# Last norm, feed-forward and quantised layer of a perceiver layer: three blocks made one, with the tokens in halves

## What was changed

One block takes the place of three. All weights are laid out on the host as the block uses them (the quantised layer's already transposed) and all their loads are issued at the block's start. Norm, row chain and wide rows are done for tokens 0 to 511 and then 512 to 1,023; signs are taken on VectorE with no transposes behind them. The squares of a wide row are summed by ScalarE's accumulator, and clipping and rounding of rows have fewer passes. The first half's wide rows stand between the second half's down projections in TensorE's order. The diff's core:

```diff
-def norm_phase(nc, tag, resid, ident, hi, lo, centre=True, second=None, channel_weight=None, rows=None):
...
-def swiglu_phase(nc, w, hi, lo, total, resid):
...
-def quantised_phase(nc, w1, b1, w2, b2, ident, resid, out):
...
+def feed_forward_phase(nc, w, ident, hi, lo, total, resid, out):
...
+        HALF, STEPS, PIECES = NT // 2, 2 * IC, 3
...
+        @block.sync
+            for k in range(PIECES):
+                sp.dma_start(piece(raw13, k), w["w13"][k]).then_inc(s[f"w13_loaded{k}"], 16)
+                if k == 0:
+                    sp.dma_start(shared[:], w["shared"]).then_inc(s["shared_loaded"], 16)
+            sp.dma_start(raw2[:].rearrange("p i n -> p (i n)"), w["w2"]).then_inc(s["w2_loaded"], 16)
+            sp.dma_start(raw_a[:], w["a"]).then_inc(s["a_loaded"], 16)
+            sp.dma_start(raw_b[:], w["b"]).then_inc(s["b_loaded"], 16)
...
+        @block.tensor
...
+            def down(n):
+                need(pe, "w2_ready", 1)
+                need(pe, "p_lo_ready", IC * (n // HALF + 1))
+                need(pe, "added", n - 1)
+                o = (n % HALF) * P
+                terms = [(x, y, c) for c in range(IC) for x, y in ((p_hi, w2_hi), (p_hi, w2_lo), (p_lo, w2_hi))]
+                for q, (x, y, c) in enumerate(terms):
+                    last = nc.tensor.matmul(down_bank(n), x[:, c, o:o + P], y[:, c, :], start=(q == 0), stop=(q == len(terms) - 1))
+                last.then_inc(s["down_done"], 1)
...
+            def hidden(n):
+                need(pe, "xt_ready", n // HALF + 1)
+                need(pe, "signed", 1)
+                need(pe, "h_used", n - 1)
+                if n == 0:
+                    need(pe, "size_read", 1)
+                if n == 1:
+                    need(pe, "prod_ready", STEPS - 1)
+                for a in range(2):
+                    for c in range(DCH):
+                        last = nc.tensor.matmul(hidden_bank(n)[:, a, :], xt[:, n, c, :], sign_a[:, c, a * 512:(a + 1) * 512], start=(c == 0), stop=(c == DCH - 1))
+                last.then_inc(s["h_done"], 1)
...
+            turn(0)
+            turn(1)
+            for k in range(IC + 1):
+                up(k)
+            for n in range(HALF):
+                down(n)
+            up(IC + 1)
+            mean_sizes()
+            for k in range(IC + 2, STEPS):
+                up(k)
+            turn_rows(0)
+            hidden(0)
+            hidden(1)
+            down(4)
+            hidden(2)
+            down(5)
+            hidden(3)
+            down(6)
+            down(7)
+            turn_hidden(0)
+            turn_hidden(1)
+            project_down(0)
+            turn_rows(1)
+            project_down(1)
+            turn_hidden(2)
+            hidden(4)
+            turn_hidden(3)
+            project_down(2)
+            hidden(5)
+            project_down(3)
+            hidden(6)
+            hidden(7)
+            turn_hidden(4)
+            for n in range(HALF, NT):
+                if n + 1 < NT:
+                    turn_hidden(n + 1)
+                project_down(n)
+        @block.scalar
...
+            def rows_whole(half):
+                need(act, "clipped", half + 1)
+                need(act, "rows_turned", half)
+                nc.scalar.activation(x_q[:], rows[:, tiles(half), :], ACT.Copy, bias=-MAGIC).then_inc(s["x_q_ready"], 1)
+            def hidden(n):
+                need(act, "h_used", n + 1)
+                need(act, "scaled_ready", 2 * (n - HALF + 1))
+                nc.scalar.activation(act_h[:, n % HALF], h[:, n % 2], ACT.Gelu).then_inc(s["act_ready"], 1)
+                need(act, "act_ready", n + 1)
+                nc.scalar.activation(junk, act_h[:, n % HALF], ACT.Square, accum_out=s2[:, 1, n:n + 1]).then_inc(s["sq_ready"], 1)
+            def hidden_whole(n):
+                need(act, "scaled_ready", 2 * (n + 1))
+                need(act, "h_turned", n - 1)
+                nc.scalar.activation(h_q[:, n % 2], scaled[:, n % 2], ACT.Copy, bias=-MAGIC).then_inc(s["h_q_ready"], 1)
...
+            square(0)
+            square(1)
+            root(0)
+            root(1)
+            split(0)
+            need(act, "shared_loaded", 16)
+            for half in range(2):
+                for c in range(DCH):
+                    hi_copy(half, c)
+            split(1)
+            split(2)
+            silu(0)
+            need(act, "w2_loaded", 16)
+            nc.scalar.activation(w2_hi[:], raw2[:], ACT.Copy).then_inc(s["w2_hi_ready"], 1)
+            p_copy(0)
+            for k in range(1, 8):
+                silu(k)
+                p_copy(k)
+            rows_square(0)
+            for k in range(8, 10):
+                silu(k)
+                p_copy(k)
+            rows_root(0, 0)
+            rows_root(0, 1)
+            silu(10)
+            p_copy(10)
+            silu(11)
+            p_copy(11)
+            rows_whole(0)
+            for n in range(HALF):
+                hidden(n)
+            hidden_root(0)
+            rows_square(1)
+            rows_root(1, 0)
+            hidden_whole(0)
+            rows_root(1, 1)
+            hidden_whole(1)
+            turned_copy(0)
+            rows_whole(1)
+            turned_copy(1)
+            hidden_whole(2)
+            hidden_whole(3)
+            turned_copy(2)
+            hidden(4)
+            turned_copy(3)
+            hidden(5)
+            hidden(6)
+            hidden(7)
+            hidden_root(1)
+            for n in range(HALF, NT + 1):
+                if n < NT:
+                    hidden_whole(n)
+                if n > HALF:
+                    turned_copy(n - 1)
...
+        @block.vector
...
+            def sizes_of(k):
+                need(dve, ("a_loaded", "b_loaded")[k], 16)
+                nc.vector.tensor_reduce(sizes[:, k:k + 1], (raw_a, raw_b)[k][:], AX_X, ALU.add, apply_absolute_value=True).then_inc(s["sizes_ready"], 1)
+            def signs(k):
+                raw, sign = ((raw_a, sign_a), (raw_b, sign_b))[k]
+                need(dve, "sizes_ready", k + 1)
+                negative = sqs[:].rearrange("p n d -> p (n d)")
+                need(dve, "signed", k)
+                need(dve, "root_ready", 2)
+                run(nc.vector.tensor_scalar(negative, raw[:], 0.0, None, ALU.is_lt))
+                nc.vector.scalar_tensor_tensor(out=sign[:].rearrange("p c n -> p (c n)"), in0=raw[:], scalar=0.0, in1=negative,
+                                               op0=ALU.is_gt, op1=ALU.subtract).then_inc(s["signed"], 1)
...
+            def rows_scale(half):
+                t = tiles(half)
+                need(dve, "q_root2", half + 1)
+                run(nc.vector.reciprocal(st[:, 8, t], st[:, 6, t]))
+                run(nc.vector.scalar_tensor_tensor(out=st[:, 8, t], in0=st[:, 8, t], scalar=D ** -0.5, in1=st[:, 4, t], op0=ALU.mult, op1=ALU.mult))
+                run(nc.vector.tensor_tensor(st[:, 7, t], st[:, 7, t], st[:, 8, t], ALU.mult))
+                run(nc.vector.tensor_scalar(st[:, 7, t], st[:, 7, t], 1e-5, None, ALU.max))
+                run(nc.vector.reciprocal(st[:, 9, t], st[:, 7, t]))
+                run(nc.vector.scalar_tensor_tensor(out=st[:, 9, t], in0=st[:, 9, t], scalar=127.0, in1=st[:, 8, t], op0=ALU.mult, op1=ALU.mult))
+                run(nc.vector.tensor_scalar(st[:, 7, t], st[:, 7, t], size[:, 0:1], None, ALU.mult))
+                for n in range(half * HALF, (half + 1) * HALF):
+                    run(nc.vector.tensor_scalar(rows[:, n, :], rows[:, n, :], st[:, 9, n:n + 1], -128.0, ALU.mult, ALU.max))
+                nc.vector.tensor_scalar(rows[:, t, :], rows[:, t, :], 127.0, MAGIC, ALU.min, ALU.add).then_inc(s["clipped"], 1)
...
+            def quantise(n):
+                need(dve, "h_q_ready", n - 1)
+                nc.vector.tensor_scalar(scaled[:, n % 2], act_h[:, n % HALF], s2[:, 6, n:n + 1], -128.0, ALU.mult, ALU.max).then_inc(s["scaled_ready"], 1)
+                need(dve, "scaled_ready", 2 * n + 1)
+                nc.vector.tensor_scalar(scaled[:, n % 2], scaled[:, n % 2], 127.0, MAGIC, ALU.min, ALU.add).then_inc(s["scaled_ready"], 1)
...
+            variance(0)
+            variance(1)
+            normalise(0)
+            normalise(1)
+            split(0)
+            for half in range(2):
+                for c in range(DCH):
+                    lo_rest(half, c)
+            split(1)
+            split(2)
+            product(0)
+            need(dve, "w2_hi_ready", 1)
+            nc.vector.tensor_tensor(w2_lo[:], raw2[:], w2_hi[:], ALU.subtract).then_inc(s["w2_ready"], 1)
+            p_rest(0)
+            for k in range(1, IC + 1):
+                product(k)
+                if k == 2:
+                    sizes_of(0)
+                if k == 4:
+                    signs(0)
+                if k < IC:
+                    p_rest(k)
+            sizes_of(1)
+            add(0)
+            add(1)
+            signs(1)
+            add(2)
+            add(3)
+            p_rest(6)
```

(266 more changed lines are left out.)

374 lines of the change are left out of this document (106 added, 268 removed).

## What the kernel has to compute

```python
def rmsnorm(x, w, eps=1e-5):
    return x * jax.lax.rsqrt(jnp.mean(x * x, axis=-1, keepdims=True) + eps) * w

# end of the delta part: h2 = x + o, W1 and W3 are 256 x 704, W2 is 704 x 256
ff = rmsnorm(h2, rms2_w)
out = h2 + jax.nn.silu(ff @ W1) * (ff @ W3) @ W2

def simple_rms_norm(x, dim):
    rms = jnp.sqrt(jnp.mean(x * x, axis=-1, keepdims=True) + 1e-6)
    return x / rms * dim ** (-0.5)

def activation_quant(x):
    scale = 127.0 / jnp.clip(jnp.max(jnp.abs(x), axis=-1, keepdims=True), 1e-5)
    return jnp.clip(jnp.round(x * scale), -128, 127) / scale

def bit_linear(x, w, b, dim_in):
    x_q = activation_quant(simple_rms_norm(x, dim_in))
    w_q = jnp.sign(w) * jnp.mean(jnp.abs(w))
    return jnp.einsum('bsd,od->bso', x_q, w_q) + b

h = bit_linear(x, w1, b1, 256)               # w1 is 1024 x 256
h = jax.nn.gelu(h, approximate=False)
return bit_linear(h, w2, b2, 1024)           # w2 is 256 x 1024

# the whole layer
x = x + xattn(_layernorm(x), ctx_512)
x = x + attn(_layernorm(x))
x = x + ffn(_layernorm(x))
```

## Where the time went without the edit

| What | us |
|---|---|
| Median of three runs | 1,788.53 (1,783.47 to 1,793.18) |
| The profiled execution's own time | 1,794.57 |
| Its span in the trace | 1,792.8 |
| TensorE busy | 1,509.0 (84%) |
| VectorE busy | 1,176.4 (66%) |
| ScalarE busy | 860.7 (48%) |
| GpSimd busy | 819.4 (46%) |

### Profiler output for the unedited kernel

One profiled execution on the slowest core, in us unless ns is written; L12 is line 12 of the kernel. 1 busy time (PEld: TensorE's weight loads), 2 busy tenths in 40 slices (PEclk: granted clock), 3 DMA queues, 4 the chain that ended last, 5 costly groups with the idle time before them and its releaser, 6 DMA issues. The chain is left out here.

```text
span 1792.8 us, 40763 instructions
## 1 busy us (share of the span) xinstructions
PE 1509.0 (84%) x17363; PEld 1246.2 (70%) x17364; DVE 1176.4 (66%) x1713; ACT 860.7 (48%) x1104; POOL 819.4 (46%) x944
## 2 busy tenths in 40 slices
PE   7589999999999998568899999898999989865834
PEld 6457777777777777447687878777787868764612
DVE  6567777777777762655677758586676858434397
ACT  4324555455545541435555556455555646323135
POOL 0147767876787661453443444454344544301010
PEclk9869999999999998679889989999889999876857
DMA  5232122212221100101111111111111111201010
GB/s 217 55 57 47 37 43 59 46 38 44 58 47 37 34 11 1 55 17 41 34 40 36 36 20 35 40 37 37 28 40 34 38 30 19 52 1 49 20 42 24
DMA packets 202993, 73.35 MB, mean 41 GB/s; under 512 B 184189, under 2 KB 193469, under 8 KB 201533
## 3 DMA queue, kind: packets, MB, share of 16 engines
q1 hardware_dynamic: 202812, 70.74, 16.9%
HBM read 43.18 MB, written 8.39 MB: 29 GB/s over the span
## 5 line engine op out<-in xcount | busy, mean ns | idle before, releaser
L893 DVE TENSOR_REDUCE a_chunk_max<-a_ps_r 128x1 f32<-128x402 f32 x512 | 288.6, 575 | 122.7 <-PE a_ps_r L712 111.0
L850 ACT ACTIVATE a_probs<-a_ps_s 128x1024 f32<-128x1024 f32 (+1 forms) x208 | 213.6, 1027 | 259.6 <-PE a_ps_s L740 248.4
L1919 DVE SCALAR_TENSOR_TENSOR d_conv<-d_pj,d_tap_cols,d_conv 128x504 f32<-128x504 f32 x336 | 244.1, 732 | 91.5 <-ACT d_conv L1714 83.1
L657 POOL TENSOR_TENSOR a_probs_lo<-a_probs 128x1024 bf16<-128x1024 f32 x128 | 241.0, 1893 | 69.1 <-ACT a_probs L850 68.7
L712 PE MATMUL a_ps_r<-a_k_both,a_q_twice 128*128 128x402 f32 x512 | 206.4, 405 | 27.5 <-DVE a_chunk_max L893 15.4
L739 PE MATMUL a_ps_s<-a_q_twice,a_k_both 128*128 128x512 f32 (+1 forms) x416 | 177.4, 426 | 0.0
L740 PE MATMUL a_ps_s<-a_q_max,a_k_hi 72*128 72x512 f32 (+1 forms) x416 | 165.9, 399 | 0.0
L756 PE MATMUL a_ps_acc<-a_v_hi,a_probs 128*128 128x65 bf16 (+1 forms) x1664 | 152.4, 195 | 0.1
L757 PE MATMUL a_ps_acc<-a_v_lo,a_probs 128*128 128x64 bf16 (+1 forms) x1664 | 150.2, 194 | 0.0
L712 PEld LDWEIGHTS a_ps_r<-a_k_both,a_q_twice 128*128 128x128 f32 x512 | 99.8, 195 | 64.4 <-DVE a_chunk_max L893 30.7
L756 PEld LDWEIGHTS a_ps_acc<-a_v_hi,a_probs 128*128 128x128 bf16 (+1 forms) x1664 | 112.1, 98 | 26.5 <-issue 11.1
(11 more groups left out here) (356 smaller groups left out, 3868.9 us busy)
## 6 DMA issues: line engine op xcount, KB each, us to landing
f_wts<-in_L_xattn_packed_dram SPq DMA_DIRECT2D x8, 1056.0 KB, 14.2
a_q_twice<-q_split SPq DMA_DIRECT2D x32, 256.0 KB, 5.9
a_k_hi<-a_k_both SPq DMA_DIRECT2D x16, 400.2 KB, 3.9
a_kv<-in_ctx_dram SPq DMA_DIRECT2D x16, 384.0 KB
a_q_max<-q_split SPq DMA_DIRECT2D x16, 256.0 KB, 3.4
d_raw_qk<-in_L_attn_qk_dram SPq DMA_DIRECT2D x16, 256.0 KB, 2.7
inv_back<-d_inv_both SPq DMA_DIRECT2D x16, 256.0 KB, 2.0
d_x_both<-inv_back SPq DMA_DIRECT2D x128, 32.0 KB, 2.1
```

The source lines that it names most:

```text
L657: nc.gpsimd.tensor_tensor(probs_lo[0:w, g % LO_RING, :], probs[0:w, g % RING, :], upper[0:w, g % RING, :], ALU.subtract).then_inc(s["lo_po ...
L850: nc.scalar.activation(probs[0:width(k), g % RING, :], ps_s[g % 2][0:width(k), :], ACT.Exp).then_inc(s["exp_done"], 1)
L893: nc.vector.tensor_reduce(chunk_max[:, rows, c:c + 1], bank[:, 0:MC], AX_X, ALU.max).then_inc(freed[u % 2], 1)
L1919: ins = nc.vector.scalar_tensor_tensor(out=dst, in0=src[:, :, 0:T - d], scalar=taps[:, col, TAPS - 1 - d:TAPS - d], in1=dst, op0=ALU.mult, ...
```

## Expected

VectorE was taken as the limit: 98 us of work plus 8 and about 8 of waits is 114, plus 25 for imperfect meshing is 139 instead of 182.8, 44 less: 1,745 us, range 1,729 to 1,763.

## Measured

Faster: a run takes 2.4% less time than it did.

The changed kernel takes 1,746.35 us (median of 4 runs, 1,744.58 to 1,748.78), the kernel before 1,790.12 (its three runs from above and one more): a ratio of 0.9756 with an interval of 0.973 to 0.9782, 43.8 us less. The prediction was 1,745.

What follows compares the result with a forecast made beforehand.

Steps and rivals of the forecast that it cites:

- VectorE's work falls from 110 to 98 us: Last 182.8 us: sums of squares (9.8 us) go to ScalarE, row passes merge (perhaps 5), doubled small operations return 3.
- The squares left as forecast: Wide hidden rows: the eight VectorE sums of squares, 9.8 us, become ScalarE accumulations.
- 3 against 5: VectorE's work: doubled small operations give back 3 us, against perhaps 5 us saved by merging separate row passes.
- 8 us idle at the start and 8 at the end: VectorE's waits in the touched part: 8 us at the start, about 8 of 11.5 in the last stretch; sum 114.
- 25 us for engines that do not mesh: Touched part: added to 114 us for ScalarE pacing wide rows, roots between functions and the second half's bare row chain.
- 11 us from early loads: Up projections: weights load during the norm, so the 13.7 us wait for split weights mostly goes; 11 us off.
- Signs run under the projections: Feed-forward stretch: signs, with mean sizes and the first half's row chain, run under up and down projections; no separate size.
- ScalarE paces each wide row: Wide rows: ScalarE's activation and square set the pace, the square alone 1,058 ns; part of the 25 us.
- Roots fall between other functions: ScalarE's order in the touched part: roots stand between other functions; part of the 25 us, no own size.
- The danger that the forecast named: Touched part: fixed orders stall TensorE, its clock drops, 58.00 us become 92, kernel 1,804 us; chance of slower 0.02.

## Afterwards

### Why the prediction was right, and where its terms were off

The prediction said that three stages that ran one after another would be laid under each other, that VectorE's work plus its unavoidable waits would set the length, 139 us for the touched part (from the end of the delta rule's output to the end of the kernel) instead of 182.8, and that the kernel would come to 1,745 us. It came to 1,746.35, with 141.2 us in the touched part.

The main cause is overlap: work that had stood alone now stands beside other engines' work. Of the 41.6 us that the touched part lost, VectorE's work is 9.2 and its waits are 32.4 (72.4 to 40.1). With four parts of the change undone at once the kernel took 1,775.85 us against 1,748.82 for the changed kernel and 1,790.31 for the kernel before in the same session, so these four parts are 27.0 of 41.5 us. With the first half's row chain and wide rows alone put behind the projections the touched part was 11.7 us longer, at unchanged busy times and clock; with the loads alone put behind the norm 8.5 us; with the eight sums of squares back on VectorE, the one part that is less work and not overlap, 5.5 us; with the sign passes alone behind the projections 2.0 us, which is hardly above the 1.65 us by which two traces of the changed kernel differ. So some 22 us are shown to be overlap and 5.5 to be less work. The remaining 15 us are placed by the traces and were not tried alone; part of them is likely neither, but padded matmuls and weights in smaller pieces.

Term by term:

- *VectorE's work falls from 110 to 98 us.* It fell to 101.1. The squares left as forecast (9.8 us less). Of the merged row passes nothing remained in the sum: five passes over all rows took 8.3 us, what replaces them on VectorE 4.2, but the rest of VectorE's operations, many of them now done once for each half, took 4.6 us more (110.4 less 9.8 less 4.1 is 96.5, and 101.1 were measured) where the forecast had set 3 against 5. Of the 4.6, 1.0 is in twelve splits of products that were not doubled (777 instead of 692 ns each).
- *8 us idle at the start and 8 at the end.* They were 4.1 (13.20 less 9.08) and 9.2 (16.60 less 7.44).
- *25 us for engines that do not mesh.* The waits between start and end were 26.8 (40.1 less 4.1 and 9.2), but mostly not where the forecast put them: in ScalarE's pace in the wide rows, in roots, and in the second half's row chain. VectorE's waits for roots come to 2.5 us (1.4, 0.8 and 0.3). In that row chain and the second half's wide rows VectorE waited for 7.5 us only (3.59 and 3.95); the other 19.2 lie in the four stretches of projections, and in three of these TensorE was busier than VectorE (20.45 against 18.80 us, 10.42 against 7.33, 16.38 against 12.08). So VectorE was not the only limit. The allowance carried the forecast, and its size was lucky.
- *11 us from early loads,* a term that stood beside the sum. The up projections start 12.9 us after the delta rule's output instead of 26.2: 13.3. With the loads late they start at 20.4, so 7.5 of the 13.3 are the early issue. Of the other 5.8, 3.9 lie between the start of the first weight split and the first matmul (6.3 us in before, 2.4 with the loads late), where the first of three pieces is split instead of two whole matrices.
- *Signs run under the projections.* They do, but not for free. The Trainium skill, "TensorE: Matmul & The Clock Gate", section "Architectural detail: the array is 16× 32×32, not 1× 128×128", says that VectorE's queue is strictly in order, and the trace agrees: the first down projection waited 2.2 us for a product half that stood behind a sign pass, and 0.2 us once the pass was moved.
- *ScalarE paces each wide row.* In the stretch where the first half's wide rows stand between down projections, TensorE was busiest (16.38 of 18.90 us, ScalarE 12.44). This step missed. In the second half's wide rows ScalarE was the busiest, but with 12.63 of 16.00 us not full (VectorE 12.05), and putting 9.0 us of sums back on VectorE cost 5.5.
- *Roots fall between other functions.* They do. The chain of waits of the changed kernel, in order of time (start, us, what), shows one:

```profile
1661.99 0.63 ACT s_p_hi L2332
1662.64 1.28 ACT L2341
1663.94 0.21 ACT q_st L2341
1664.17 0.19 DVE q_st L2504
```

The 1.28 us are a table load ahead of a root, and the row chain waits for it. The Trainium skill, "ScalarE: Activation LUTs", section "What ACT_TABLE_LOAD costs", gives 1,283 ns for the load, which the trace bears out, and another 1,380 ns to drain; here the load begins 0.02 us after the copy ahead of it ends and the root starts 0.02 us after the load, so no such drain is seen.

The danger that the forecast named, a TensorE that stalls until its clock falls, did not come: the mean granted clock in the touched part rose from 0.72 to 0.78. A short fall came in one of the two traces of the changed kernel, behind the 2.2 us wait at the first down projection, and cost 1.5 us.

### What to carry to other kernels

Where one engine is full in a stage and another in the next, count each engine's work over both stages: here VectorE's 110 us in 183 showed the room, and laying the stages under each other by halves returned more (waits down by 32 us) than the work that was taken away (9 us). A gain is tested by putting one piece back at a time and then all together; if the pieces add up, as 29.3 against 28.2 us here at equal clocks, they are separate. What is laid under a full engine is not free when it stands in an in-order queue ahead of that engine's next operand: a sign pass of 3.5 us on VectorE held TensorE up for 2.2.

### What the runs showed of the hardware that was not expected

A last chunk of 64 rows cost TensorE more here than one of 128. The kernel before multiplied W2's last 64 rows as 64; the changed one pads them with zeros. Matmuls of one down projection of before, in order of time (start, us, what):

```profile
1689.07 0.28 PE L2288 MATMUL s_down<-s_w_lo,s_p_hi 128*128 128x256 f32 x1
1689.19 0.28 PE L2288 MATMUL s_down<-s_w_hi,s_p_lo 128*128 128x256 f32 x1
1689.40 0.38 PE L2288 MATMUL s_down<-s_w_hi,s_p_hi 64*128 64x256 f32 x1
1689.62 0.28 PE L2288 MATMUL s_down<-s_w_lo,s_p_hi 64*128 64x256 f32 x1
1689.74 0.28 PE L2288 MATMUL s_down<-s_w_hi,s_p_lo 64*128 64x256 f32 x1
1689.95 0.38 PE L2288 MATMUL s_down<-s_w_hi,s_p_hi 128*128 128x256 f32 x1
1690.17 0.28 PE L2288 MATMUL s_down<-s_w_lo,s_p_hi 128*128 128x256 f32 x1
```

Starts are 0.12 us apart, but 0.21 or 0.22 around each change between 128 and 64 rows. The additions behind the down projections follow every 2.53 us in before (granted clock 1.00 from 1,683 to 1,698 us) and every 2.16 us in the kernel whose last four down projections run without wide rows between them. Over eight that is 3.0 us, an estimate from these rows; it was not run alone.

The same wait can end at either clock. Ahead of the first down projection TensorE waited 2.23 us in one trace of the changed kernel and 2.27 in the other. In the first its matmuls soon fell to starts 0.21 us apart, at the lower level of 1.2 GHz, and the next projection began 3.49 us after the first; in the second they stayed 0.12 us apart, at 2.4 GHz, and it was 2.23 us. The rows of the first two down projections follow (stretch, length, busy us and instructions of PE, PEld, DVE, ACT and POOL, mean granted clock, DMA share, GB/s): first the changed kernel's two traces; then the kernels with the first half's rows behind the projections, with the loads behind the norm and with the sums of squares on VectorE; then those with the sign passes behind the projections and with all four edits.

```profile
1639.28:1645.15 5.87, 5.87 (x37) 5.87 (x38) 3.07 (x3) 0.00 (x0) 0.00 (x0) 0.71 0.01 3
1643.16:1647.55 4.39, 4.39 (x37) 4.39 (x38) 2.97 (x3) 0.00 (x0) 0.00 (x0) 1.00 0.01 4
1642.13:1647.99 5.86, 5.86 (x37) 5.86 (x37) 3.06 (x3) 0.00 (x0) 0.00 (x0) 0.71 0.01 3
1653.16:1659.03 5.87, 5.87 (x37) 5.87 (x37) 3.07 (x3) 0.00 (x0) 0.00 (x0) 0.71 0.01 3
1642.21:1648.09 5.88, 5.88 (x37) 5.88 (x37) 3.06 (x3) 0.00 (x0) 0.00 (x0) 0.71 0.01 3
1640.05:1644.42 4.37, 4.37 (x36) 4.37 (x37) 3.21 (x3) 0.45 (x1) 0.00 (x0) 1.00 0.01 4
1649.31:1653.69 4.38, 4.38 (x36) 4.38 (x37) 3.21 (x3) 0.45 (x1) 0.00 (x0) 1.00 0.01 4
```

In the first five TensorE had waited 2.2 or 2.3 us, and the clock fell in four of them; in the last two it had waited 0.2 us, and the clock stayed. That is 1.48 of the 1.65 us between the two touched parts of the changed kernel.
